# Three staging and three quantized buffers in the feed-forward stage, with windows of five chunks

## The diff under test

The phase gets three float32 staging slots instead of two and three quantized buffers instead of two, both taken in turn. The memory for them comes from the hidden activations and the slots of the third weight: a window has 5 chunks instead of 6 (nine windows a round instead of eight), and the third weight 6 slots instead of 7. The scratch buffer of w2's quantization moves into the freed place. The first load of w2 in a round waits for the end of the attention phase, as that of w1 does.

```diff
-SG = 6
+SG = 5
...
-O_S1B = 15360
+O_S1B = 23552
 O_S1C = 88064
-NQD = 2
+FSTO = (8192, 10240, 86016)
+QDO = (15360, 16384, 17408)
+NQD = 3
...
-        stg_free = [None, None]
+        stg_free = [None, None, None]
...
-        w3_free = [self.T_LN2] * 7
+        w3_free = [self.T_LN2] * 6
...
-                ssl = self.gst % 2
+                ssl = self.gst % 3
...
-                                out=P.f32(O_FST + ssl * 2048, 1024),
+                                out=P.f32(FSTO[ssl], 1024),
...
-                t_q, t_sf = quant_half(O_FST + ssl * 2048, wsel,
-                                       P.bf(O_QD + qsl * 1024, 1024), t_ld,
+                t_q, t_sf = quant_half(FSTO[ssl], wsel,
+                                       P.bf(QDO[qsl], 1024), t_ld,
                                        extra=[sq_free[qsl]])
...
         def prep_w3(c, war):
-            sl = c % 7
+            sl = c % 6
...
-            d2, tk2 = prep_w12(c, 1, P.fw2_in, O_W2T, w2t_free, None)
+            d2, tk2 = prep_w12(c, 1, P.fw2_in, O_W2T, w2t_free, war0)
```

More of the change, by code:

```diff
@@ L1162, in prep_w12 @@
                                 .rearrange("p (cc q) -> p cc q", q=128),
-                                in_=P.bf(O_QD + qsl * 1024, 1024)
+                                in_=P.bf(QDO[qsl], 1024)
                                 .rearrange("p (cc q) -> p cc q", q=128),
@@ L1181, in prep_w3 @@
                             e.dma_start(
-                                out=P.f32(O_FST + ssl * 2048, 1024)
+                                out=P.f32(FSTO[ssl], 1024)
                                 .rearrange("p (m q) -> p m q", q=128),
@@ L1194, in prep_w3 @@
                 qsls.append(qsl)
-                t_q, t_sf = quant_half(O_FST + ssl * 2048, 2,
-                                       P.bf(O_QD + qsl * 1024, 1024), t_ld,
+                t_q, t_sf = quant_half(FSTO[ssl], 2,
+                                       P.bf(QDO[qsl], 1024), t_ld,
                                        extra=[sq_free[qsl]])
@@ L1324, in ph_g @@
                 hid_rd[cw] = pe_now
-            for sl in range(7):
+            for sl in range(6):
                 w3_free[sl] = pe_now
```

## The program it belongs to

```python
def _quantize(w):
    gamma = jnp.mean(jnp.abs(w))
    return jnp.clip(jnp.round(w / (gamma + EPS)), -1.0, 1.0)
def _bitlinear(x, w):
    return jnp.matmul(x, _quantize(w).T)
...
x1 = _bitlinear(x, w1)      # w1: 5632 x 2048
x2 = _bitlinear(x, w2)      # w2: 5632 x 2048
hidden = jax.nn.sigmoid(x1) * x2
return _bitlinear(hidden, w3)   # w3: 2048 x 5632
...
x = x + _L0_attn_ref(_layernorm(x), ...)
x = x + _L0_ffn_ref(_layernorm(x), w1, w2, w3)
```

## Baseline

| What | Value |
|---|---|
| Time, median of 2 runs | 7829.84 us (7796.72 to 7862.97) |
| Time of the profiled execution | 7737.17 us |
| Its span, slowest core | 7735.6 us |
| TensorE matmul busy | 4423.9 us (57%) |
| VectorE busy | 2460.9 us (32%) |
| ScalarE busy | 1658.1 us (21%) |
| Chain that ended last | PE 43%, DMA 23%, DVE 17%, ACT 8%, issue 6% |
| Load of 512 KB of weights, issue to landing | 4.2 us (528 of them) |
| DMA transpose, issue to landing | 4.5 us (528 of them) |

### One profiled run, no edit

How to read it: one execution, slowest core, us unless ns; L and a number is a source line. 1 busy time by engine, 2 the same in 40 slices (tenths; PEclk the granted TensorE clock), 3 DMA queues, 4 the chain that set the end, 5 groups by cost and what they waited for, 6 DMA issues and landing times.

```text
span 7735.6 us, 59615 instructions; the slowest of 8 cores (7682.5 to 7735.6 us)
## 1 busy us (share of the span) xinstructions
PE 4423.9 (57%) x20148; PEld 1987.8 (26%) x20148; DVE 2460.9 (32%) x4159; ACT 1658.1 (21%) x2088; POOL 104.3 (1%) x149
## 2 busy tenths in 40 slices
PE   0003437767786466666654435775888466566666
PEld 0002113323333122222221212332333222222222
DVE  4553253321112233333333244331111333233333
ACT  0003112220112322323231111222100323323322
POOL 0000000000000000000000000000000000000000
PEclk9998655558897788888876565555999688788888
DMA  8771100005431866566674100002443356765555
GB/s 246 262 237 56 21 2 3 3 22 98 68 55 28 153 124 127 133 117 130 128 147 119 32 12 3 3 4 66 66 62 62 66 126 144 147 131 131 130 127 127
DMA packets 927034, 718.78 MB, mean 93 GB/s; under 512 B 597984, under 2 KB 851952, under 8 KB 904208
## 3 DMA queue, kind: packets, MB, share of 16 engines
q1 hardware_dynamic: 278224, 477.44, 20.7%
q10 hardware_dynamic: 559104, 138.81, 13.1%
q0 software_dynamic: 89408, 98.71, 8.5%
HBM read 657.89 MB, written 16.78 MB: 87 GB/s over the span
## 4 chain that ended last, share of the span: by engine, by line
PE 43%; DMA 23%; DVE 17%; ACT 8%; issue 6%; ACTq 2%; another core or an unknown queue 1%; DVEq 1%; POOL 0%; SPq 0%; POOLq 0%
DMA arena<-arena 13%; PE P L1012 11%; PE P L1298 8%; PE P L1268 6%; DMA arena<-ffn_w 5%; PE P L970 3%; DMA arena<-out_w 3%; ACT arena L1117 2%; PE PT L376 2%; PE P L763 2%; PE P L773 2%; PE P L769 2%; DVE arena L1099 2%; DVE arena L1105 2%; DVE arena L1109 2%
## 5 line engine op out<-in xcount | busy, mean ns | idle before, releaser
L1268 PE MATMUL P<-arena 128*128 128x512 bf16 x2816 | 813.5, 454 | 1178.7 <-DVE arena L1279 1178.1
L1012 PE MATMUL P<-arena 128*128 128x512 bf16 x4096 | 885.3, 379 | 7.0 <-ACT arena L986 7.0
L1117 ACT ACTIVATE arena<-arena,b_m,invg 128x1024 bf16<-128x1024 f32 x352 | 434.8, 1235 | 1971.3 <-DMA arena<-arena 1970.6
L1268 PEld LDWEIGHTS P<-arena 128*128 128x128 bf16 x2816 | 310.7, 113 | 1667.3 <-issue 1457.9
L1243 PE MATMUL P<-arena 128*128 128x512 bf16 x2816 | 626.4, 381 | 27.8 <-DMA arena<-arena 27.8
L1298 PE MATMUL P<-arena 128*128 128x512 bf16 x2816 | 614.9, 379 | 6.9 <-DVE arena L1313 5.4
L1023 DVE TENSOR_TENSOR arena<-arena,P 128x512 f32<-128x512 f32 x256 | 176.0, 688 | 1242.1 <-PE P L1012 1242.1
L376 PE MATMUL PT<-idn,arena 128*128 128x128 bf16 x1152 | 145.7, 307 | 700.0 <-DVE arena L691 269.8
L1012 PEld LDWEIGHTS P<-arena 128*128 128x128 bf16 x4096 | 400.2, 98 | 492.2 <-issue 10.8
L1125 DVE TENSOR_TENSOR arena<-arena 128x1024 bf16<-128x1024 bf16 x352 | 236.5, 689 | 746.7 <-ACT arena L1122 746.5
L1122 ACT ACTIVATE arena<-arena,b_p,invg 128x1024 bf16<-128x1024 f32 x352 | 436.5, 1240 | 34.3 <-ACT arena L1117 1.9
(11 more groups left out here) (126 smaller groups left out, 3955.6 us busy)
## 6 DMA issues: line engine op xcount, KB each, us to landing
arena<-ffn_w SPq DMA_DIRECT2D x528, 512.0 KB, 4.2
arena<-ffn_w SPq DMA_DIRECT2D x120, 1024.0 KB, 5.4
arena<-out_w POOLq DMA_DIRECT2D x64, 1024.0 KB, 12.5
arena<-h SPq DMA_DIRECT2D x40, 1024.0 KB, 5.5
arena<-out_w POOLq DMA_DIRECT2D x8, 2048.0 KB, 25.9
out<-arena SPq DMA_DIRECT2D x16, 1024.0 KB, 7.9
arena<-ffn_w SPq DMA_DIRECT2D x16, 768.0 KB, 4.8
arena<-arena ACTq DMA_TRANSPOSE x528, 4.5
```

Source lines behind the costliest of these rows:

```text
L1012: e.matmul(P.P0[:, (j % 4) * 512: (j % 4) * 512 + 512], P.bf(O_Y1 + kc2 * 1024 + j * 128, 128), P.bf(O_W2QS[s3] + (kc2 % 8) * 512, 512), s ...
L1117: t1 = P.op("scalar", lambda e, s1o=s1o: e.activation(out=P.bf(s1o, 1024), in_=P.f32(src_off, 1024), func=AF.Sign, bias=P.b_m05[:], scale= ...
L1268: e.matmul(P.P1[:, 1024:1536], P.bf(d2 + kc * 128, 128), P.bf(O_LN2T + kc * 1024 + nn * 512, 512), start=(kc == 0), stop=(kc == NKC - 1)),
```

## A guess before measuring

The prediction took feed-forward weight preparation, 29.3 us a chunk, to bound the kernel. Waits of 3.1 and 1.6 us made 4.7 us a chunk; crowding left 3.3 us, 290 us in all, giving 7540 us, range 7390 to 7720 us.

## On the chip

The kernel now needs 5.2% less time.

The changed kernel takes 7432.89 us (median of 11 runs, 7337.16 to 7576.25); the kernel before, beside it, 7813.04 us (10 runs). The ratio is 0.9479, with a 95% interval of 0.9416 to 0.9541. The profiled execution after took 7349.41 us, with a span of 7347.8 us, 387.8 us less than before.

The account below looks back on a forecast made before the run.

Parts of the forecast that it names:

- the third staging slot: In the feed-forward weight preparation: a third slot brings loads early enough to allow 1.6 us less before the last third-weight half.
- the preparation loop: Gated feed-forward stage: quantizing one chunk's weights during the previous chunk's products sets the pace, 29.3 us a chunk; TensorE idles.
- two waits for transfers: In the feed-forward weight preparation: transfers of 3.15 us and 5.39 us stand in the chain; 3.1 and 1.6 us come out.
- 3.3 us a chunk: Feed-forward weight preparation: the gain kept out of 4.7 us because transfers will crowd, 290 us in all.
- the most to be had: Feed-forward weight preparation: the largest possible gain, 4.7 us a chunk, 414 us over 88 chunks.
- The first wait: Before the second weight's quantization: VectorE waits 3.15 us for a first-weight transpose to release a buffer; about 3.1 us goes.
- The second wait: Between the second weight's quantization and the last third-weight half: 5.39 us shrinks to about 3.8 us, 1.6 us less.
- Crowding: DMA in the feed-forward loop: loads and transposes crowd, so 3.3 us of the 4.7 us a chunk is kept.
- The floor read from the DMA's busy share: Feed-forward loop: at 0.66 busy the DMA holds about 24 us of transfer a chunk, against a shortened interval of 24.6 us.
- The ninth window: Feed-forward down-projection: one more window adds little, as length goes by chunks; five take about 34.7 us instead of 41.6.

## Looking back

### Why the prediction was right, and which of its terms were off

**The main cause.** Putting the quantized buffers back to two, with three staging slots and five-chunk windows kept, gives the time of the kernel before (ratio 1.0023, interval 0.9983 to 1.0062). Putting the staging slots back to two, with three quantized buffers kept, leaves the mean interval between two sigmoids inside a window at 25.3 us, where the whole change has 25.4 us and the kernel before 29.3 us. So the third quantized buffer made the kernel faster, and the third staging slot did not. With two quantized buffers, the second weight could be quantized only when a transpose of the first weight had landed, and the third weight only when one of the second had; the sigmoid, and with it half of the x2 product, stood behind both.

**The direction and the place held.** The prediction said that the preparation loop, not TensorE, sets the pace, and that two waits for transfers would leave the chain. TensorE's idle time before the x2 product (which waits for the sigmoid) fell from 1178.7 to 819.6 us, and 387.8 us came off the span. It forecast 7540 us, a gain of 290 us from the median of before, 7829.84 us; measured was a median of 7432.89 us, and a ratio of 0.9479 to the kernel before run beside it. Between the profiled executions, 7737.17 and 7349.41 us, the gain is 388 us: a third more than forecast.

**The mis-sized term: 3.3 us a chunk.** The prediction added up two waits for transfers, 3.1 and 1.6 us, to 4.7 us a chunk as the most to be had, and kept 3.3 us of it because transfers would crowd. From first to last sigmoid the two rounds take 3064.4 us before and 2703.1 us after. Less 14 down-projections of 41.6 us and 16 of 34.7 us, that leaves 2482 and 2148 us in 86 intervals: 28.9 and 25.0 us. The gain is 3.9 us a chunk, 334 us in all.

- The first wait was to vanish, for 3.1 us. VectorE's wait for a transpose ahead of the second weight fell from 3.9 to 1.5 us a chunk in the first round, so 2.4 us came out. The 3.15 us came from one preparation (2.79 us as VectorE's idle time) and were below the mean; and the third buffer serves only the first half, the second half still waits for a transpose.
- The second wait was to shrink by 1.6 us. What is left of the 3.9 us for it, by difference, is 1.5 us.
- Crowding was to take 1.4 us off. With only half of every weight load brought, transposes land after 3.4 us in place of 5.5 us, the interval inside a window is 23.8 us in place of 25.1 us (means of eight cores), and the kernel takes some 84 to 89 us less. So crowding costs about 1.3 us an interval even against loads that are still there by half, and the 1.4 us was not far off. A part of it is what remains of the first wait, which falls to 0.5 us with the halved loads.
- What was too small was the most to be had. With the halved loads the two rounds take 2588.3 us from first to last sigmoid, 23.6 us an interval without the down-projections: 5.2 us under the 28.9 us of before, where 4.7 us was to be the limit.

**What was left out of the sum.** The remaining 54 us of the span (387.8 less 334) lie outside these intervals.

- The first chunk of each round: from the end of the layer norm's last transposes to the first sigmoid it takes 49.0 us (63.9 us before) in the first round and 44.9 us (54.2 us) in the second, 24 us less together.
- Another 6.4 us had come off ahead of the first round's feed-forward stage, where the kernel is unchanged. The cores of the kernel before lie up to 17.7 us apart at that point, so this is not put down to the change.
- The other 11 us or so were not taken apart.
- The last down-projection of each round. Windows of six leave two chunks for it. VectorE's 16 additions into the residual, 1.22 us each, then set its time: 19.87 us, where two sixths of 41.6 us would be 13.9 us. Windows of five leave four chunks, and the matmuls set the time again, at 28.05 us. That is about 6 us a round. From the two timelines, before and after, at the end of the second round:

```profile
7706.14 19.87 DVE L1313 SCALAR_TENSOR_TENSOR arena<-P,arena 128x1024 f32<-128x1024 f32 x16 [0.18 <-PE P L1298]
```

```profile
7313.07 28.05 PE L1300 MATMUL P<-arena 128*128 128x512 bf16 x128
```

**A step that fell: the third staging slot.** The prediction said that the third staging slot brings loads early enough to allow the gain. It isn't needed: with two staging slots and three quantized buffers the interval inside a window is 25.3 us. With two slots the load is the last thing that the third weight waits for, but it lands by the time ScalarE has issued the second weight's transposes: in the preparation read, ScalarE went on 0.15 us after that issue, as it does with three slots (0.16 us).

**The floor read from the DMA's busy share.** The prediction set 24 us of transfer a chunk against an interval of 24.6 us and expected the interval to stay above that floor. It did (25.0 us), and in the window read the DMA engines are 0.98 busy where they were 0.81. With half of the loads' bytes taken away, which brought the DMA share of the first round from 0.74 to 0.47, the interval still takes 23.7 us: that much is a chain of engine steps and transposes. Whether the DMA itself sets the 25 us, or a full DMA only lengthens the transposes in that chain, these runs do not separate.

**The ninth window** of a round (windows of five chunks in place of six) was to add little, since the down-projection's length goes by its chunks. With the windows of five alone the ratio is 0.9982 (0.9945 to 1.002). The rule holds from six chunks to five and to four (41.60, 34.70 and 28.05 us), and not for the two chunks that were left over before (19.87 us).

### What to carry to other kernels

When a buffer is filled by one engine and emptied by a transfer, count whose landing gives it back: one buffer more there takes the transfer out of the chain, and one more at the other end of the pipeline can be worth nothing, as the third staging slot was. Take such a wait from its mean over the stage, not from one pass of the chain: 3.15 us in the pass that was read, 3.9 us on average. And when several sizes change at once, put each back alone: here the third quantized buffer carried the gain, and the memory for the third staging slot brought nothing to the loop.

### What the runs showed of the hardware that was not expected

A small DMA transpose is sensitive to loads running beside it. With the same bytes to move, it landed after a median of 4.5 us in the kernel before, 5.5 us with three staging and three quantized buffers, and 3.4 us when the loads beside it were halved. A third staging slot without the third quantized buffer lengthened it as well, to 5.1 us, and brought no time back. Transposes are also dear for their bytes: in the first round of the changed kernel (2555 to 3916 us) they took 37.3% of the DMA engines' time for 66.36 MB, and the loads 36.3% for 130.95 MB.
